# Exponentials written over the scores in PSUM, turned from there into two SBUF buffers

**Profiler page.** One profiled execution on the slowest core, in us unless ns is written; L12 is line 12 of the kernel. 1 busy time (PEld: TensorE's weight loads), 2 busy tenths in 40 slices (PEclk: granted clock), 3 DMA queues, 4 the chain that ended last, 5 costly groups with the idle time before them and its releaser, 6 DMA issues.

```text
span 1334.5 us, 20649 instructions
## 1 busy us (share of the span) xinstructions
PE 1221.9 (92%) x6397; PEld 1048.2 (79%) x6398; DVE 921.6 (69%) x1333; ACT 747.8 (56%) x1170; POOL 467.7 (35%) x335
## 2 busy tenths in 40 slices
PE   7899899989989999889989998987999899999998
PEld 5687787778778789778778777976787688888886
DVE  5567767667668657676676766777589836488885
ACT  5455556556556556555655655654323626588772
POOL 3324535435444443453443544264533210000002
PEclk9999999999999999899999999998999999999999
DMA  7356657657566575566665765593347458399993
GB/s 181 87 140 182 173 125 198 173 139 202 162 160 179 156 189 144 158 183 146 183 175 129 206 167 138 100 202 55 72 168 278 146 198 267 113 339 343 358 330 103
DMA packets 268774, 238.57 MB, mean 179 GB/s; under 512 B 74880, under 2 KB 215584, under 8 KB 268720
## 3 DMA queue, kind: packets, MB, share of 16 engines
q1 hardware_dynamic: 266112, 232.84, 61.8%
q0 software_dynamic: 1280, 4.20, 0.9%
q10 hardware_dynamic: 1344, 1.05, 0.3%
HBM read 170.42 MB, written 67.60 MB: 178 GB/s over the span
## 4 chain that ended last, share of the span: by engine, by line
PE 44%; DVE 21%; DMA 12%; issue 10%; SPq 7%; ACT 5%; DVEq 0%; ACTq 0%; POOL 0%
DMA p_groups<-Tt 9%; DVE Ks L739 6%; SPq L417 5%; PE ps_turn L165 4%; PE ps_turn L166 4%; PE ps_turn L167 4%; DVE stat L876 4%; DVE Tt L889 3%; PE ps_out L2419 3%; PE ps_out L2421 3%; PE ps_out L2420 3%; PE ps_scores L2395 3%; PE ps_scores L2393 3%; PE ps_scores L2394 2%; ACT Ks L585 2%
## 5 line engine op out<-in xcount | busy, mean ns | idle before, releaser
L552 POOL TENSOR_TENSOR PTb<-PTr,PTb 128x896 fp32r<-128x896 f32 (+1 forms) x112 | 222.4, 1986 | 302.3 <-ACT PTb L699 302.3
L692 ACT ACTIVATE Pe<-ps_scores,stat 128x896 f32<-128x896 f32 (+1 forms) x112 | 104.2, 931 | 214.7 <-DVE stat L876 214.7
L889 DVE STREAM_TRANSPOSE Tt<-Pe 128x896 f32<-128x896 f32 (+1 forms) x112 | 116.4, 1039 | 140.0 <-DMA p_groups<-Tt 123.2
L536 POOL TENSOR_TENSOR cT_lo<-cT_raw,cT_hi 128x384 fp32r<-128x384 f32 (+2 forms) x124 | 125.8, 1034 | 163.9 <-ACT cT_hi L575 163.9
L1069 PE MATMUL ps_out<-PTb,Vs 128*128 128x256 f32 x728 | 110.5, 290 | 66.1 <-DVE U L869 66.0
L739 DVE SCALAR_TENSOR_TENSOR Ks<-ps_turn,bkc,Ks 64x384 fp32r<-64x384 f32 (+2 forms) x224 | 141.7, 633 | 41.7 <-ACT Ks L585 37.1
L1069 PEld LDWEIGHTS ps_out<-PTb,Vs 128*128 128x128 f32 x728 | 100.4, 193 | 85.1 <-issue 80.2
L165 PE MATMUL ps_turn<-cT_hi,Wkv_hi 128*128 128x384 f32 (+2 forms) x448 | 156.6, 350 | 0.4 <-DVE Vs L745 0.4
L166 PE MATMUL ps_turn<-cT_lo,Wkv_hi 128*128 128x384 f32 (+2 forms) x448 | 156.2, 349 | 0.0
L167 PE MATMUL ps_turn<-cT_hi,Wkv_lo 128*128 128x384 f32 (+2 forms) x448 | 156.0, 348 | 0.0
L167 PE MATMUL ps_turn<-Wkv_hi,cT_lo 128*128 128x512 f32 (+1 forms) x364 | 142.9, 392 | 0.0
(11 more groups left out here) (425 smaller groups left out, 2627.2 us busy)
## 6 DMA issues: line engine op xcount, KB each, us to landing
wu_raw<-in_L_ffn_W_dram SPq DMA_DIRECT2D x64, 1024.0 KB, 6.7
p_groups<-Tt SPq DMA_DIRECT2D x224, 112.0 KB, 2.7
PTr<-p_groups SPq DMA_DIRECT2D x56, 448.0 KB, 3.4
p_groups<-Tt SPq DMA_DIRECT2D x224, 96.0 KB, 2.6
PTr<-p_groups SPq DMA_DIRECT2D x56, 384.0 KB, 3.6
raw<-in_ctx_dram SPq DMA_DIRECT2D x64, 192.0 KB, 3.7
raw<-in_ctx_dram SPq DMA_DIRECT2D x30, 256.0 KB, 4.2
raw<-in_ctx_dram SPq DMA_DIRECT2D x32, 160.0 KB
```

The source lines that it names most:

```text
L536: nc.gpsimd.tensor_tensor(cT_lo[s][:, k, 0:wide], cT_raw[s][:, k, 0:wide], f32(cT_hi[s][:, k, 0:wide]), ALU.subtract).then_inc(sem("ctx_lo ...
L552: nc.gpsimd.tensor_tensor(PTb[m % 2][:, 1, :, 0:cols], PTr[m % 2][:, :, 0:cols], f32(PTb[m % 2][:, 0, :, 0:cols]), ALU.subtract).then_inc( ...
L889: nc.vector.transpose(Tt[:, :, 0:tiles * BLOCK].rearrange("p q (t i) -> p q t i", i=BLOCK), Pe[:, 0:tiles * P].rearrange("p (t q j) -> p q ...
```

**Starting point.**

| what | value |
|---|---|
| time, median of 3 runs (lowest to highest) | 1338.29 us (1332.0 to 1344.08) |
| time of the profiled execution | 1336.22 us |
| span of its trace | 1334.5 us |
| PE busy | 1221.9 us (92%) |
| PEld busy | 1048.2 us (79%) |
| DVE busy | 921.6 us (69%) |
| ACT busy | 747.8 us (56%) |
| POOL busy | 467.7 us (35%) |
| turn of the scores, DVE line 889, 128 x 896 | 1.106 us each |
| exp, ACT line 692, 128 x 896, and the read of its sum | 1.010 and 0.192 us |
| max of the scores, DVE line 876, 128 x 896 | 1.087 us |

**Computes.**

```python
x = x + _L0_xattn_ref(_layernorm(x), ctx, Wq, bq, Wkv, bkv, Wproj, bproj)
x = x + _L0_attn_ref(_layernorm(x), WQ, WK, WV_down, WV_up)
x = x + _L0_ffn_ref(_layernorm(x), Wg, bg, W1, b1, W2, b2)

# _L0_xattn_ref
kv = (ctx @ Wkv + bkv).reshape(B, K, 2, H, hd).transpose(2, 0, 3, 1, 4)
attn = softmax(einsum('bhnd,bhkd->bhnk', q * SCALE, k))
out = einsum('bhnk,bhkd->bhnd', attn, v)
```

**Patch.** Exp writes its result over the scores in their PSUM buffer, and Pe is gone. VectorE turns from PSUM. Tt has two buffers, taken in turns, so that a turn waits for the stores of the turn two steps back. TensorE's scores now wait for the turn that read their buffer two steps back, where they waited for its exp; exp no longer waits for the turn of the step before.

```diff
-        Pe = sb(at, "Pe", [P, VALID[0]])
-        Tt = sb(at + 4 * VALID[0], "Tt", [P, GROUPS, 7 * BLOCK])
+        Tt = [sb(at + 4 * VALID[0] * i, f"Tt{i}", [P, GROUPS, 7 * BLOCK]) for i in range(2)]
...
# store_groups
-                                 Tt[g * BLOCK:(g + 1) * BLOCK, :, 0:cols]).then_inc(sem("p_stored"), 16)
+                                 Tt[m % 2][g * BLOCK:(g + 1) * BLOCK, :, 0:cols]).then_inc(sem("p_stored"), 16)
...
# load_groups
-                sp.wait_ge(sem("p_stored"), 64 * n + 65)
+                sp.wait_ge(sem("p_stored"), 64 * n + 129)
...
# before the loop
-                sp.sem_inc(sem("p_stored"), 1)
+                sp.sem_inc(sem("p_stored"), 65)
...
# ScalarE, loop
-                            act.wait_ge(sem("p_turned"), n0 + g + 1)
-                            nc.scalar.activation(Pe[:, 0:VALID[c]], S_cols(c, 0, VALID[c], g % 2), ACT.Exp,
+                            nc.scalar.activation(S_cols(c, 0, VALID[c], g % 2), S_cols(c, 0, VALID[c], g % 2), ACT.Exp,
...
# VectorE, loop
                             dve.wait_ge(sem("p_stored"), 64 * (n0 + g) + 1)
                             nc.vector.transpose(
-                                Tt[:, :, 0:tiles * BLOCK].rearrange("p q (t i) -> p q t i", i=BLOCK),
-                                Pe[:, 0:tiles * P].rearrange("p (t q j) -> p q t j", q=GROUPS, j=BLOCK)) \
+                                Tt[g % 2][:, :, 0:tiles * BLOCK].rearrange("p q (t i) -> p q t i", i=BLOCK),
+                                S_cols(g // NP, 0, tiles * P, g % 2).rearrange("p (t q j) -> p q t j", q=GROUPS, j=BLOCK)) \
...
# TensorE, unit(BE, ...)
                         if i == 0:
+                            pe.wait_ge(sem("p_turned"), pairs_before(BE, 0) + 1)
...
# TensorE, loop
-                        pe.wait_ge(sem("p_exp"), n0 + max(m, 1))
+                        pe.wait_ge(sem("p_turned"), n0 + max(m, 1))
```

**Outcome.** Change in run time: -0.52%.

| kernel | time, median | ratio to before, 95% interval |
|---|---|---|
| before | 1338.29 us (1332.0 to 1344.08, 11 runs) | |
| changed | 1332.34 us (1325.36 to 1336.36, 11 runs) | 0.9948 [0.9923, 0.9974] |

The change gains 6 us, half a per cent, where 50 us were forecast. The page's first lines of the changed kernel show an engine load like that of before: the span, then busy us of each engine.

The account below looks back on a forecast made before the run. TensorE's waits for VectorE's late U were taken to bound the loop: at most 65 us of stalls plus some 10 us of slow clock, about a third kept, gain 50 us, giving 1288 us, 8 times in 10 between 1268 and 1318.

Parts of the forecast that it names:

- The bottleneck: Loop over the first seven samples: TensorE idles almost only in output matmuls waiting 64.3 us for VectorE's late sum U.
- That wait should go: VectorE's wait at the turn of the scores for the store of the previous pair's Tt, 123.2 us, should vanish.
- What replaces it is the latency from max through exp to turn: On VectorE in the loop: 0.6 us per pair more than the earlier 16.2 us, in all some 60 us.
- the sum: Loop total: at most 65 us of stalls plus some 10 us of slow clock, less about a third; gain 50 us.
- the sum's last term: VectorE, then nearly as full as TensorE in the loop, keeps about a third of the stall and slow-clock time.
- A turn from PSUM costs what it did from SBUF: VectorE's turn was taken as unchanged at 1.11 us, since max reads the same PSUM columns in 1.09 us.
- The new wait of the scores for the turn rarely binds: TensorE's scores wait for the turn two pairs back; key and value pieces already wait for VectorE work behind it.
- The way to no gain that was named: In half the pairs scores wait for the turn, 1.2 us after exp's end: TensorE plus 67 us, 1340 us; no separate chance.
- 65 us of stalls and some 10 us of slow clock to be had: In the loop: at most 65 us of TensorE stalls removable, and some 10 us of slow clock behind them.
- the third kept: Share of the loop's stall and slow-clock time that VectorE, nearly as full as TensorE, would keep: about a third.
- the 60 us for exp: Added VectorE time in the loop for the latency from max through exp to turn, some 60 us.

**Why the prediction was wrong.**

The main cause of the small gain: VectorE was held up twice in a step, by two waits that end close together, and the change took away one, the turn's wait for the store of Tt. The other is its wait for ScalarE, in whose list the cast of the blocks reloaded from HBM stands ahead of the key and value copies that VectorE splits next. With that cast moved behind the copies, and nothing else, the changed kernel took 1288.3 us in place of 1332.34; with the cast left in place but not waiting for the reload, the loop took 694.3 us in place of 726.3 (one execution).

Point by point:

- **The bottleneck was read rightly.** TensorE's idle time in the loop is its wait for U, and U is late because VectorE is. With the change and the cast behind the copies together TensorE stood 15.8 us for U in place of 64.3.
- **"That wait should go" held.** The turn's wait for the store fell from 123.2 to 20.8 us.
- **The step that failed: "What replaces it is the latency from max through exp to turn", some 60 us more on VectorE.** The wait for exp rose from 16.2 to 34.7 us, 18.5 and not 60. What replaced the store was VectorE's wait for ScalarE's copies, 68.3 us before and 148.9 after, which the sum did not hold at all. VectorE's waits for the store, exp and the copies added up to 207.7 us before and 204.4 us after. So the sum's last term, that VectorE keeps about a third of the 75 us, failed with it: TensorE's wait for U went from 64.3 to 62.0 us, and nearly all of it was kept.
- **The trace of before held the warning, at the very stall that the prediction traced, 428 us.** Its timeline there:

```profile
421.80 0.94 ACT L699 CAST PTb<-PTr 128x896 fp32r<-128x896 f32 x1
422.65 2.15 ACT L585 ACTIVATE Ks<-ps_turn,bkc 64x322 fp32r<-64x322 f32 x4
...
423.17 1.11 DVE L889 STREAM_TRANSPOSE Tt<-Pe 128x896 f32<-128x896 f32 x1 [1.00 <-DMA p_groups<-Tt]
424.31 2.27 DVE L739 SCALAR_TENSOR_TENSOR Ks<-ps_turn,bkc,Ks 64x322 fp32r<-64x322 f32 x4
```

  The first two of ScalarE's four copies end at about 422.65 + 2.15 / 2 = 423.7 us, and the split starts at 424.31, behind the turn. With ScalarE's list as it ran, the split could have started some 0.6 us earlier without the turn's wait and no more, though the turn had waited 1.00 us, and 1.82 us in the step before. The measured stall shrank from 3.10 to 2.69 us. The cast did not wait for the reload in this step; in others it did, as here, where it waited 1.27 us and the turn 3.20:

```profile
449.15 0.94 ACT L699 CAST PTb<-PTr 128x896 fp32r<-128x896 f32 x1 [1.27 <-DMA PTr<-p_groups]
450.00 1.38 ACT L585 ACTIVATE Ks<-ps_turn,bkc 64x512 fp32r<-64x512 f32 x2
...
450.44 0.98 DVE L889 STREAM_TRANSPOSE Tt<-Pe 128x768 f32<-128x768 f32 x1 [3.20 <-DMA p_groups<-Tt]
```

  The copies ended at 451.38 us and the split started at 451.45, so of these 3.20 us not 0.1 was to be had. Read so, all 68 turns that waited for a store, 123.2 us, left the split that followed room to start earlier by at most 1.5 us each (median 0.4), about 32 us together; this is an estimate from the timeline of before, which leaves ScalarE's list as it ran. The chain of waits names the last releaser only; the one that came close behind it limited the gain. The Trainium skill, in "PSUM — Partial Sum Buffer", section "Engine vs sequencer instructions", says that the queues of ScalarE and VectorE are strict FIFO. The trace agrees at the stall that the changed kernel still has, at 431 us: ScalarE stood idle for 0.52 us until the reload landed, then cast at 425.27 us, and the copies behind the cast in its list began at 426.12 us.
- **A turn from PSUM costs what it did from SBUF:** right, 1.106 us both for 128 x 896.
- **The new wait of the scores for the turn rarely binds:** right; TensorE has no wait at the scores in the changed kernel. The reason given, that key and value pieces wait for later work of VectorE anyway, was not tested. The way to no gain that was named (1340 us by that wait) is not what happened.
- **65 us of stalls and some 10 us of slow clock to be had:** borne out in part, by another edit. With the cast moved as well, the loop shrank from 731.0 to 685.2 us, 46 us; TensorE's busy time in it fell from 667.08 (80 to 812 us) to 659.29 us (80 to 767 us), 8 us, with the mean granted clock up from 0.98 to 1.00. A gain near the 50 us forecast was there, but it needed a second edit that the sum does not hold; that the two sizes are alike, and that this kernel's 1288.3 us meets the 1288 forecast, bears out neither the third kept nor the 60 us for exp.

The change is worth far more with the cast behind the copies than by itself: moving the cast alone took the kernel before from 1334.52 to 1318.38 us, the move and the change together to 1288.3, so that the change gives 30 us there and 6 us alone. What remains open is the rest of 9.1 us between the two kernels that free the copies (loops of 694.3 and 685.2 us, one execution each), what an earlier reload would give, and why moving the cast alone gave 16 us where nearly none was expected; the stalls of that kernel were not traced one by one.

**What to carry to other kernels.**

Before a wait on the critical chain is priced, look at the next instruction of the waiting engine and ask when its other inputs are ready: the gain at this instruction is at most the distance to the second-latest, not the length of the wait. In an engine that works through a list, put what waits for a long round trip behind what another engine needs at once, when its own consumer has a step to spare. And where two edits each give little, run them together once before either is given up.

**What the runs showed of the hardware.**

Exp of 128 x 896 took 1.010 us from PSUM to SBUF and 0.982 us from PSUM to PSUM; of 128 x 705, 0.851 and 0.822 us. The Trainium skill, in "ScalarE: Activation LUTs", section "Step-by-step: what each stage is for", says that ScalarE writes faster to PSUM than to SBUF; the rows agree, by some 28 ns an instruction, which is about 3 us in the 112 of the loop. VectorE's turn of 128 x 768 went from 0.973 us out of SBUF to 0.962 us out of PSUM.
